# Sort halves of a graph kernel built in two steps each, and a GpSimd drain ahead of the last scatters

## Chip, cores and metric

The kernel runs on one core of a Trainium2 chip. The metric is the device time of one execution in microseconds (us), lower is better; a comparison is the ratio of the time after to the time before. The engines are named as the profile names them: PE is TensorE (PEld its weight loads), DVE is VectorE, ACT is ScalarE, POOL is GpSimd, SP is SyncE.

## What is computed

A graph layer over 3125 nodes and 53125 edges with 256 features, and then a mixture of 8 experts. Cut to what matters:

```python
h    = layernorm(x) @ weight_l
msgs = edge_weight[:, None] * h[dst]
agg  = segment_sum(msgs, src, 3125)
x    = x + agg + bias_l + layernorm(x) @ weight_r + bias_r
# experts: logits, softmax, argmax; each token to one expert, capacity 489
x    = x + scatter(expert(gather(layernorm(x)))) * probability
```

Each node's row of the sum collects the projected rows `h[dst]` of its edges. The edges do not come in the order of the block of 128 nodes to which their `src` belongs, so the kernel sorts them by block on the chip.

## The kernel before

**Stages.** The nodes form 25 blocks of 128 (`NB`), in 5 groups of 5 (`NG`, `UN`). The edges lie on 125 partitions and are handled in 6 parts, each with a sort of its own (`s` = 0 to 5), of 50 columns for the first and 75 for the others. First the rows of `x` are normalized, projected and stored to `h_rows` in HBM. Then there are 6 rounds: in round `s` the aggregation of sort `s` runs over the 25 blocks (slots `t` = 0 to 24), and on the same engines, in between, the sort of part `s + 1` is made. The sort of part 0 lies beside the projection, ahead of the rounds. The last round (`s` = 5) has no sort beside it but the second layernorm and the router. Then come the 8 experts.

**A sort.** PE puts the records of the edges in order by products with one-hot matrices. The operands are built by DVE: `record_rows` (line 305, a multiplication) writes `at_blk`, for every edge column its six record fields in the columns of the edge's block, and one `tensor_scalar` for each edge column (line 1167) writes `at_rank`, the one-hot of the edge's rank. For each edge column PE makes `SPAN[s]` products of `at_rank` with `at_blk` into `ps_sort` (line 852, 3 for sort 0, 4 for the others). The columns are cut in 5 pieces and each piece in two halves (`halves`): 5 and 5 columns in sort 0, 8 and 7 in the others, so 10 halves for each sort. `build_half` (lines 1159 to 1169) makes one half: it waits until PE has used up the same half of the piece before (`sort_used`), issues one `record_rows` over the whole half and then the one-hots, one for each column. PE follows in `sort_half` (lines 844 to 854): it waits for the record product (`row_ready`) and then for each column's one-hot (`rank_ready`). In the rounds a half is built in the slots of `HALF_SLOTS`: slots 10 to 19 in round 0, slots 5, 6, 7, 9, 10, 11, 13, 14, 16 and 17 in rounds 1 to 4. At the end of a sort DVE takes the tables out (`take_table`), which releases ACT's index copies of the next round.

**A slot of a round.** POOL gathers the rows of `h_rows` for the block by indirect DMAs (line 466), 2 for a block in round 0, 3 in rounds 1 to 4, 4 in round 5, with the last block shorter: 440 in all. It waits for `idx`, which ACT writes (`copy_idx`, line 596) once PE has finished the same block place of the group before (`agg_done`), since the buffer `landed` holds five blocks. PE multiplies the fetched rows with a weighted one-hot (line 872), DVE adds the result to the block (line 1201) and builds the weighted one-hots for the next group (line 1191). The order on DVE in a slot is written out by hand: first the half of the sort, if the slot has one, then the block's addition, then the one-hots of the block that comes five later. On PE it is the block's aggregation and then the half of the sort.

**The end.** Expert `e` ends in two halves of output tiles; POOL scatters each with two indirect DMAs that add to the output (`send`, line 505), after it has waited for `z_ready` from DVE. The scatters of expert 6 and of expert 7 stand behind the loop, in one nest of loops. Then POOL waits for all of them (line 522). At the close of the program every engine drains (line 103) and meets the others.

Of the kernel before, what the change touches and what calls it, by code (L numbers as in the profile page):

```python
# [26 lines left out]
P = 128  # L27
N_NODES, D, F_HID, N_EXP = 3125, 256, 1024, 8
# [5 lines left out]
EP = 125  # L34
EVEN_P = EP - EP % 16
EC = N_EDGES // EP
CC = 75
# [4 lines left out]
NG = NB // UN  # L42
WIDE = (CC - PAD,) + (CC,) * (SC - 1)
PIECES = tuple(w // NG for w in WIDE)
# [5 lines left out]
SPAN = tuple(min(k + 1, NJ) for k in POP)  # L50
# [24 lines left out]
def graph_moe(nc, x, src, dst, edge_weight, weight_l, bias_l, weight_r, bias_r,  # L75
# [27 lines left out]
    with ctx:  # L103
# [196 lines left out]
        def record_rows(eng, first, wide, piece, g, c0, c1, now=False):  # L300

            of = (rec_now[:, bass.ds(g * piece + c0, c1 - c0), None, :] if now else
                  rec[:, bass.ds(first + g * piece + c0, c1 - c0), None, :])

            return eng.tensor_tensor(  # L305
                at_blk[:, c0:c1, :].rearrange("p c (b i) -> p c b i", i=REC),
                in_blk[:, 0:NB * wide].rearrange("p (b c) -> p c b", c=wide)[:, bass.ds(g * piece + c0, c1 - c0), :, None]
                .broadcast_to([EP, c1 - c0, NB, REC]),
                of.broadcast_to([EP, c1 - c0, NB, REC]), ALU.mult)
# [99 lines left out]
        def _(pool):  # L409
# [91 lines left out]
            def send(e, s, h):  # L501
                after(pool, S["z_ready"], 2 * e + (h + 1))
                for t in (2 * h, 2 * h + 1):
                    rows = P if t < NT - 1 else SLOTS - (NT - 1) * P
                    pool.indirect_dma_start(  # L505
                        out, bass.IndirectOffsetOnAxis(ap=row_to[0:rows, s, t:t + 1], axis=0),
                        z_sb[0:rows, t, :], None,
                        bounds_check=N_NODES - 1, oob_is_err=False, compute_op=ALU.add).then_inc(s_out[t], 16)
# [6 lines left out]
            with pool.Fori(0, (N_EXP - 2) // 2) as q:  # L515
                for s in range(2):
                    expert(2 * q + (1 + s), 1 - s)
            for e in range(N_EXP - 2, N_EXP):
                for h in range(2):
                    send(e, e % 2, h)  # L520
            for t in range(NT):
                pool.wait_ge(s_out[t], 16 * N_EXP)

# [255 lines left out]
        def _(pe):  # L779
# [64 lines left out]
            def sort_half(s, h):  # L844

                g, i = h // 2, h % 2
                c0, c1 = halves(PIECES[s])[i]
                pe.wait_ge(S["row_ready"], 2 * (g + s * NG) + (i + 1))
                for c in range(c0, c1):
                    pe.wait_ge(S["rank_ready"], g * PIECES[s] + sum(WIDE[:s]) + (c + 1))  # L850
                    for j in range(SPAN[s]):
                        last = pe.matmul(ps_sort[:, j, 0:LW], lhsT=at_rank[:, c, j * P:(j + 1) * P],  # L852
                                         rhs=at_blk[:, c, :], start=False, stop=False)
                last.then_inc(S["sort_used"], 1)
# [216 lines left out]
        def _(dve):  # L1071
# [87 lines left out]
            def build_half(s, h):  # L1159

                g, i = h // 2, h % 2
                c0, c1 = halves(PIECES[s])[i]
                first = s * CC + (CC - WIDE[s]) + g * PIECES[s]
                dve.wait_ge(S["sort_used"], 2 * (g + s * NG) + (i + 1))
                record_rows(dve, s * CC + (CC - WIDE[s]), WIDE[s], PIECES[s], g, c0, c1, s > 0).then_inc(S["row_ready"], 1)
                for c in range(c0, c1):
                    dve.tensor_scalar(at_rank[:, c, 0:SPAN[s] * P], iota_rank[0:EP, 0:SPAN[s] * P],  # L1167
                                      rank[:, first + c:first + c + 1], None,
                                      ALU.is_equal).then_inc(S["rank_ready"], 1)

            def take_table(Q, at, pop, k):

# [418 lines left out]
```

## Time and profile before

| what | us |
|---|---|
| median of 3 runs before | 878.49 (875.71 to 883.93) |
| the profiled execution | 877.1 |
| its span, first to last instruction | 875.4 |
| DVE busy | 651.9 |
| POOL busy | 528.7 |
| PE busy | 693.1 |
| mean granted PE clock | 0.885 of 2.4 GHz |

The span is 1.7 us shorter than the time of the same execution; sums below are made against these two. A row of a timeline reads: start, duration, engine, line, operation, what it writes and reads, how many merged instructions, and in brackets the idle time of the engine before it with what ended it. Two DVE instructions that follow each other overlap a little, so that the distance from start to start is shorter than the duration.

### The profile page before, as it was taken

The page shows a single profiled execution, that of the slowest core. Times are in us where ns is not written, and L with a number is a line of the kernel's source. Part 1 is how long each engine was busy: PE and PEld are TensorE (multiplying, and loading weights), DVE is VectorE, ACT ScalarE, POOL GpSimd, SP SyncE. Part 2 cuts the span into 40 slices and gives each one's busy share as a digit, 9 for nine tenths or more (in the row PEclk, how much of TensorE's full clock was granted, in tenths as well). Part 3 has the DMA queues.
Part 4 walks back from the last instruction along what each step waited for, and adds up shares of the span by engine and source line. Part 5 has one row for each costly group of instructions (what it writes and reads, how often), then busy time and mean ns, then how long its engine had stood idle before and what let it go on. Part 6 is the DMA issues. An engine that isn't in the chain of part 4 may idle for free.

```text
span 875.4 us, 14278 instructions
## 1 busy us (share of the span) xinstructions
PE 693.1 (79%) x4538; PEld 567.1 (65%) x4538; DVE 651.9 (74%) x1736; ACT 283.9 (32%) x706; POOL 528.7 (60%) x541
## 2 busy tenths in 40 slices
PE   4786885888778865987778856898775999999992
PEld 3573564676557643765456635676663999999991
DVE  5885998898899879988798855576654667776642
ACT  5569651000100010001000001232342666777750
POOL 6007766777777777777777777777703144444422
PEclk9795798799879998999699988877966999999996
DMA  7113322333333333333333345555525345545400
GB/s 231 62 62 93 107 81 86 105 95 100 107 104 97 104 108 103 102 99 107 102 108 98 104 142 166 169 163 163 168 76 143 104 129 136 141 106 126 93 10 8
DMA packets 52144, 96.41 MB, mean 110 GB/s; under 512 B 10404, under 2 KB 34932, under 8 KB 52084
## 3 DMA queue, kind: packets, MB, share of 16 engines
q0 software_dynamic: 27136, 64.67, 27.4%
q1 hardware_dynamic: 24660, 30.71, 10.7%
q8 instruction: 33, 0.54, 0.3%
q10 hardware_dynamic: 288, 0.26, 0.1%
q14 instruction: 27, 0.22, 0.1%
HBM read 83.06 MB, written 13.76 MB: 111 GB/s over the span
## 4 chain that ended last, share of the span: by engine, by line
PE 53%; DVE 30%; issue 8%; DVEq 3%; DMA 2%; POOL 2%; ACT 1%; ACTq 0%; POOLq 0%
PE bank L872 16%; DVE late L1167 7%; PE bank L1012 7%; PE bank L1013 7%; PE bank L1014 7%; PE ps_sort L852 7%; DVE late L305 6%; DVE early L1191 5%; DVE nodes L1201 3%; PE bank L862 2%; PE bank L806 2%; DVE steps L1098 2%; DVE rank L1139 2%; PE bank L864 1%; POOL landed L466 1%
## 5 line engine op out<-in xcount | busy, mean ns | idle before, releaser
L466 POOL DMA_INDIRECT landed<-h_rows,idx x440 | 429.5, 976 | 189.5 <-issue 118.8
L872 PE MATMUL bank<-landed,early 128*128 128x256 f32 x880 | 264.1, 448 | 78.3 <-issue 50.4
L872 PEld LDWEIGHTS bank<-landed,early 128*128 128x128 f32 x880 | 182.5, 220 | 133.4 <-issue 81.2
L596 ACT ACTIVATE idx<-t_dst 128x3 uint32 (+4 forms) x150 | 30.2, 203 | 430.1 <-PE bank L872 430.0
L852 PE MATMUL ps_sort<-late 125*128 125x150 bf16 x1650 | 123.3, 230 | 30.7 <-DVE late L1167 30.4
L852 PEld LDWEIGHTS ps_sort<-late 125*128 125x128 bf16 x1650 | 109.3, 98 | 53.5 <-DVE late L305 43.9
L1201 DVE TENSOR_TENSOR nodes<-nodes,bank 128x256 f32<-128x256 f32 x150 | 61.9, 413 | 91.9 <-PE bank L872 90.9
L1167 DVE TENSOR_SCALAR late<-iota_rank,rank 125x512 bf16<-125x512 f16 (+1 forms) x425 | 124.2, 360 | 0.0
L1191 DVE TENSOR_SCALAR early<-iota_node,t_src,t_w 128x128 f32<-128x128 f32 x400 | 115.2, 356 | 0.0
L490 POOL DMA_INDIRECT landed<-norm_rows,row_from x32 | 33.9, 1059 | 109.6 <-ACT row_from L721 59.5
L1533 DVE TENSOR_TENSOR hid<-early,hid 128x490 fp32r<-128x490 f32 x64 | 42.6, 666 | 47.5 <-ACT early L742 47.4
L505 POOL DMA_INDIRECT out_dram<-nodes,row_to x32 | 52.0, 1624 | 33.7 <-DVE nodes L1527 23.1
L305 DVE TENSOR_TENSOR late<-steps,bank 125x1200 bf16<-125x1200 bf16 (+1 forms) x50 | 65.7, 1315 | 0.0
L1012 PE MATMUL bank<-xnT,w_parts 128*128 128x490 f32 x128 | 49.8, 389 | 1.9 <-issue 1.9
L1013 PE MATMUL bank<-xnT,w_parts 128*128 128x490 f32 x128 | 49.7, 388 | 0.0
L1014 PE MATMUL bank<-xnT,w_parts 128*128 128x490 f32 x128 | 49.6, 387 | 0.0
L741 ACT ACTIVATE hid<-bank,b_cols 128x490 fp32r<-128x490 f32 x64 | 43.0, 671 | 12.4 <-PE bank L1014 7.2
L742 ACT ACTIVATE early<-bank,b_cols 128x490 f32<-128x490 f32 x64 | 42.5, 664 | 0.0
L1013 PE MATMUL bank<-w_parts_nodes,hid 128*128 128x256 f32 x128 | 36.3, 283 | 0.0
L1014 PE MATMUL bank<-w_parts_nodes,hid 128*128 128x256 f32 x128 | 36.3, 283 | 0.0
L1012 PE MATMUL bank<-w_parts_nodes,hid 128*128 128x256 f32 x128 | 36.3, 283 | 0.0
L1013 PE MATMUL bank<-w_parts_steps,hid 128*128 128x256 f32 x128 | 36.0, 281 | 0.0
(203 smaller groups left out, 1092.3 us busy)
## 6 DMA issues: line engine op xcount, KB each, us to landing
late<-in_L_ffn_w_dram SPq DMA_DIRECT2D x16, 1024.0 KB, 5.3
landed<-h_rows,idx POOLq DMA_INDIRECT x440
h_rows<-early SPq DMA_DIRECT2D x5, 640.0 KB, 3.4
norm_rows<-early SPq DMA_DIRECT2D x5, 640.0 KB, 3.6
nodes<-in_x_dram SPq DMA_DIRECT2D x4, 640.0 KB, 6.6
out_dram<-nodes SPq DMA_DIRECT2D x4, 640.0 KB
nodes<-in_x_dram SPq DMA_DIRECT2D x1, 512.0 KB
out_dram<-nodes SPq DMA_DIRECT2D x1, 512.0 KB
```

The costliest lines, as they stand in the source:

```text
L305: return eng.tensor_tensor(at_blk[:, c0:c1, :].rearrange("p c (b i) -> p c b i", i=REC), in_blk[:, 0:NB * wide].rearrange("p (b c) -> p c ...
L466: pool.indirect_dma_start(fetched[:, u * NJ + j, :], None, h_rows, bass.IndirectOffsetOnAxis(ap=idx[:, u, j:j + 1], axis=0)).then_inc(Q["f ...
L505: pool.indirect_dma_start(out, bass.IndirectOffsetOnAxis(ap=row_to[0:rows, s, t:t + 1], axis=0), z_sb[0:rows, t, :], None, bounds_check=N_ ...
L741: act.activation(hid[:, 0, f, 0:EVEN], b(UP[f])[:, 0:EVEN], ACT.Relu, bias=bias_f)
L852: last = pe.matmul(ps_sort[:, j, 0:LW], lhsT=at_rank[:, c, j * P:(j + 1) * P], rhs=at_blk[:, c, :], start=False, stop=False)
L872: last = pe.matmul(b(AG[u])[:, 0:D], lhsT=hot[:, u * NJ + j, :], rhs=fetched[:, u * NJ + j, :], start=(j == 0 and own is None), stop=(j == ...
L1012: pe.matmul(outp, lhsT=left(0), rhs=right(0), start=first, stop=False)
L1013: pe.matmul(outp, lhsT=left(0), rhs=right(1), start=False, stop=False)
L1014: return pe.matmul(outp, lhsT=left(1), rhs=right(0), start=False, stop=last)
L1167: dve.tensor_scalar(at_rank[:, c, 0:SPAN[s] * P], iota_rank[0:EP, 0:SPAN[s] * P], rank[:, first + c:first + c + 1], None, ALU.is_equal).th ...
L1191: last = dve.tensor_scalar(hot[:, u * NJ + j, :], iota_node[:, :], t_src[:, bass.ds(at + (u * pop + j), 1)], t_w[:, bass.ds(at + (u * pop ...
L1201: dve.tensor_tensor(acc[:, g * UN + u, :], acc[:, g * UN + u, :], b(AG[u])[:, 0:D], ALU.add).then_inc(Q["acc_added"], 1)
```

## The change

Each half is built in two steps. The columns of a half are cut at `mid`, the upper middle: 8 columns become 4 and 4, 7 become 4 and 3, 5 become 3 and 2. For each step there is a record product over its columns and then its one-hots. The record product no longer signals `row_ready`, and PE no longer waits for it in `sort_half`; it waits for the one-hots alone, which DVE issues behind the product of their step. And POOL executes one `drain` between the scatters of expert 6 and those of expert 7.

```diff
@@ block.gpsimd
-            for e in range(N_EXP - 2, N_EXP):
-                for h in range(2):
-                    send(e, e % 2, h)
+            for h in range(2):
+                send(N_EXP - 2, 0, h)
+            pool.drain()
+            for h in range(2):
+                send(N_EXP - 1, 1, h)
@@ sort_half, block.tensor
-                pe.wait_ge(S["row_ready"], 2 * (g + s * NG) + (i + 1))
@@ build_half, block.vector
-                record_rows(dve, s * CC + (CC - WIDE[s]), WIDE[s], PIECES[s], g, c0, c1, s > 0).then_inc(S["row_ready"], 1)
-                for c in range(c0, c1):
-                    dve.tensor_scalar(at_rank[:, c, 0:SPAN[s] * P], iota_rank[0:EP, 0:SPAN[s] * P],
-                                      rank[:, first + c:first + c + 1], None,
-                                      ALU.is_equal).then_inc(S["rank_ready"], 1)
+                mid = (c0 + c1 + 1) // 2
+                for m0, m1 in ((c0, mid), (mid, c1)):
+                    record_rows(dve, s * CC + (CC - WIDE[s]), WIDE[s], PIECES[s], g, m0, m1, s > 0)
+                    for c in range(m0, m1):
+                        dve.tensor_scalar(at_rank[:, c, 0:SPAN[s] * P], iota_rank[0:EP, 0:SPAN[s] * P],
+                                          rank[:, first + c:first + c + 1], None,
+                                          ALU.is_equal).then_inc(S["rank_ready"], 1)
```

## Rows read from the trace of the kernel before

**Rows 1.** The page, part 4: the chain that ended last

```profile
PE 53%; DVE 30%; issue 8%; DVEq 3%; DMA 2%; POOL 2%; ACT 1%; ACTq 0%; POOLq 0%
```

**Rows 2.** Windows: rounds 0, 1 and 4; us, busy us and instructions by engine, PE clock, DMA

```profile
66.30:137.20 70.90, 54.68 (x401) 40.74 (x402) 59.27 (x142) 48.88 (x178) 48.37 (x50) 0.81 0.31 92
137.20:232.40 95.20, 74.02 (x487) 57.91 (x485) 84.57 (x233) 8.25 (x37) 72.98 (x73) 0.87 0.34 100
...
420.80:514.10 93.30, 72.34 (x485) 54.21 (x483) 76.09 (x212) 6.81 (x30) 71.05 (x74) 0.91 0.35 103
```

**Rows 3.** The gathers of line 466: durations in ns min/median/max; and the waits of POOL

```profile
L466 POOL DMA_INDIRECT landed<-h_rows,idx x440: 942/946/1997, 66.3 to 636.2; - x147
...
POOL landed L466 <- issue: 118.8, 388, 0.7
POOL landed L466 <- ACT idx L596: 70.7, 52, 48.2
```

**Rows 4.** Timeline, POOL and ACT at the end of round 0

```profile
122.17 1.95 POOL L466 DMA_INDIRECT landed<-h_rows,idx  x1 [1.07 <-ACT idx L596]
...
136.15 0.20 ACT L596 ACTIVATE idx<-t_dst 128x3 uint32<-128x3 f32 x1 [1.52 <-PE bank L872]
...
137.16 0.94 POOL L466 DMA_INDIRECT landed<-h_rows,idx  x1 [2.68 <-ACT idx L596]
```

**Rows 5.** Timeline, ACT and POOL: index copy and first gather of round 1, slot 22

```profile
220.33 0.20 ACT L596 ACTIVATE idx<-t_dst 128x3 uint32 x1 [6.96 <-PE bank L872]
...
223.66 0.95 POOL L466 DMA_INDIRECT landed<-h_rows,idx  x1 [0.30 <-issue]
```

**Rows 6.** The same two of round 4, slot 23

```profile
500.85 0.20 ACT L596 ACTIVATE idx<-t_dst 128x3 uint32 x1 [6.15 <-PE bank L872]
...
509.06 0.94 POOL L466 DMA_INDIRECT landed<-h_rows,idx  x1 [0.30 <-issue]
```

**Rows 7.** Groups by form: DVE's record products and one-hots; busy us, mean ns of one

```profile
L1167 DVE TENSOR_SCALAR late<-iota_rank,rank 125x512 bf16<-125x512 f16 x375 | 112.0, 367 | 0.0
...
L305 DVE TENSOR_TENSOR late<-steps,bank 125x1200 bf16<-125x1200 bf16 x25 | 34.9, 1394 | 0.0
...
L305 DVE TENSOR_TENSOR late<-steps,bank 125x1050 bf16<-125x1050 bf16 x25 | 30.9, 1235 | 0.0
```

**Rows 8.** Timeline, DVE and POOL: a half of 8 columns in round 0

```profile
96.95 1.40 DVE L305 TENSOR_TENSOR late<-steps,bank 125x1200 bf16<-125x1200 bf16 x1
...
98.26 2.42 DVE L1167 TENSOR_SCALAR late<-iota_rank,rank 125x512 bf16<-125x512 f16 x8
...
99.36 0.95 POOL L466 DMA_INDIRECT landed<-h_rows,idx  x1 [0.30 <-issue]
```

**Rows 9.** Timeline, DVE and POOL: a half of 7 columns in round 1; the last long gather

```profile
186.27 1.92 DVE L1167 TENSOR_SCALAR late<-iota_rank,rank 125x512 bf16<-125x512 f16 x7
186.31 2.00 POOL L466 DMA_INDIRECT landed<-h_rows,idx  x1 [0.30 <-issue]
...
188.10 0.41 DVE L1201 TENSOR_TENSOR nodes<-nodes,bank 128x256 f32<-128x256 f32 x1
...
472.75 2.00 POOL L466 DMA_INDIRECT landed<-h_rows,idx  x1 [0.30 <-ACT idx L596]
```

**Rows 10.** Timeline, DVE: the last half of the first sort, 5 columns

```profile
60.72 0.93 DVE L305 TENSOR_TENSOR late<-steps 125x750 bf16<-125x750 bf16 x1
61.57 1.23 DVE L1167 TENSOR_SCALAR late<-iota_rank,rank 125x384 bf16<-125x384 f16 x5
```

**Rows 11.** Timeline of POOL at the end; and line 103, the close (ns, start us)

```profile
845.75 1.54 POOL L505 DMA_INDIRECT out_dram<-nodes,row_to  x1 [0.30 <-issue]
856.61 1.57 POOL L505 DMA_INDIRECT out_dram<-nodes,row_to  x1 [9.33 <-DVE nodes L1527]
...
864.75 1.54 POOL L505 DMA_INDIRECT out_dram<-nodes,row_to  x1 [0.30 <-issue]
...
L103 POOLq DRAIN  x1: 7422/7422/7422, 867.7 to 867.7; - x1
```

## The prediction

> **What bounds the kernel now.** I read the page first, then the windows of the rounds, then the waits of POOL and its timeline beside ACT's. The page's chain gives PE 53% and DVE 30% and POOL 2% [rows 1], and DVE is the busiest engine of round 1 with 84.57 us of 95.20 [rows 2]. That suggests DVE or PE as the bound. POOL's own rows say otherwise. A gather takes 0.946 us at the median [rows 3], and the next one starts 0.30 us after its end [rows 5]: one gather each 1.25 us. Round 4 has 24 x 3 + 1 = 73 gathers, 91.3 us of its 93.3 us; round 1 has as many in 95.2 us [rows 2]. In all, 440 gathers start between 66.3 and 636.2 us, 569.9 us, of which 439 x 1.25 = 549 us are this pace. So POOL sets the length of the rounds, and only about 21 us of them are anything else.
>
> Whether POOL waits is read from the distance between the end of an index copy on ACT and the first gather that needs it. Where POOL is starved this distance is 0.81 us: the copy at 136.15 ends at 136.35, the gather starts at 137.16 [rows 4]. I paired all 150 copies with their gathers in this way. The distance is 0.81 for the last six blocks of round 0, for the first of round 1 and for its slot 5; that is where POOL loses time to DVE, 8 to 9 us in all, with single waits up to 2.68 us [rows 4]. In round 1 the smallest distance behind that is in slots 10 to 23, 3.13 us in slot 22 (220.53 to 223.66) [rows 5]; slot 11 has 2.8 us, before most of the effects below have gathered. In rounds 2 to 4 it is 8.0 us or more (501.05 to 509.06) [rows 6]. The label "ACT idx" on a gather with 0.30 us before it means nothing: an index copy merely ended in that gap.
>
> The rest of POOL's excess is in long gathers. Nine of the 440 take 1.84 to 2.00 us instead of 0.95; they start at 122.17, 180.24, 186.31, 206.26, 263.70, 279.76, 360.05, 384.85 and 472.75 us [rows 3, 4, 9]. Each ends 0.11 to 0.14 us after the end of a run of DVE's one-hots, but for the first one. At 186.31 a gather starts with the run of 7 that began at 186.27 and ended at 188.19; it ends at 188.31 [rows 9]. The runs beside long gathers are the ones without a bubble (1.92 us for 7, 2.18 for 8); where a gather gets through in its usual 0.95 us, the run is longer (2.42 us for 8) [rows 8, 9]. So in some runs POOL is shut out until the run ends.
>
> The tail has a row of its own: POOL's last scatter ends at 866.3, and then POOL's closing drain takes 7.42 us, from 867.7 to 875.1, with every other engine done [rows 11].
>
> **Record products.** The change adds 60 record products, one for each half, and no columns. A product of 8 columns takes 1.394 us, of 7 1.235, so 0.159 us a column and 0.12 us fixed [rows 7]. From start to start, 8 columns take 1.31 us (96.95 to 98.26), which leaves 1.31 - 8 x 0.159 = 0.04 us fixed [rows 8]; the 5 columns of the first sort 0.85 us, 0.06 fixed [rows 10]. No row shows two products in one half. Bounds: 0.04 us below, 0.37 us above, the duration of a whole one-hot [rows 7]. I take 0.10 us, near the product's own two values. Where it is on the path:
> - First sort: the last five halves follow each other on DVE, ahead of the first table. The first five have gaps in which DVE waits for PE. 5 x 0.10 = +0.5 us.
> - Sort 1, in round 0: all ten halves lie end to end on DVE, and POOL is starved behind them. 10 x 0.10 = +1.0 us.
> - Sorts 2 to 5: hidden under POOL's pace, as long as the distances hold; ten halves take 1.0 us of the 3.13 - 0.81 = 2.3 us in round 1, and of 7 us later.
>
> **PE's missing wait and earlier start.** PE can begin after 4 columns' product, some 4 x 0.159 = 0.64 us sooner, but it ends with DVE's last one-hot all the same, and that is not earlier. I take 0; bounds +0.1 and -0.5 us a half in round 1, where PE runs a half late, none elsewhere.
>
> **Shorter runs of one-hots.** A run of 8 becomes two of 4 with a product between. 8 take 2.18 us, so 4 take about 1.1. A gather that is shut out from the start of a run should end 0.12 us after 1.1, so 1.2 us after the run's start instead of 2.3: it loses 0.2 us at most instead of 1.0. Of the nine, the one in round 0 lies where POOL waits anyway: 0. Three lie in round 1, 3.1 us; but there POOL can gain only what is left of its distance, 2.3 - 1.0 = 1.3 us, before slot 22 starves it: -1.3 us. Five lie in rounds 2 to 4, with 5.0 us together; less 0.2 each, -4.0 us. All of these pass on to the end, because POOL paces round 5 as well. What is late next is the index copy, and DVE behind it; with 7 us of room in rounds 2 to 4 it does not become so. Bounds: 0 if a gather is shut out over the product too, -8 us if PE's earlier start frees round 1 fully.
>
> Why shut out: the Trainium skill, "SBUF — State Buffer", section "Who interferes with whom", says that DVE's `tensor_scalar` in a mode that uses two ports and GpSimd exclude each other for a whole instruction, and its section on the bandwidth intuition gives the release as about 115 ns after DVE's end; the trace's 0.11 to 0.14 us agrees. But by "a whole instruction" the wait could not pass one one-hot, and a run's length would not matter; the rows show waits over a run of seven. Taken to the letter this rule says that splitting a run wins nothing, and it is the second rival below.
>
> **The drain.** The added drain comes when POOL has issued the scatters of expert 6, at 847.3 us, and POOL's next work starts at 856.61, released by DVE: 9.3 us of idle time [rows 11]. A drain as long as the closing one, 7.42 us, is hidden there. No row shows what the closing drain's length depends on. If it works off something left by the 504 indirect DMAs, 15 ns for each, the added one takes over 500 of them, and the closing one keeps 4. If it is a fixed price of every drain behind DMAs, nothing changes. Bounds: 0 and -7.4 us. The DMAs themselves were done before it began, since the waits of line 522 come first; an idle engine with 7.42 us of work speaks for something that has piled up. I take 0.8 us for what remains, so -6.6 us.
>
> **Sum.** +0.5 + 1.0 - 1.3 - 4.0 - 6.6 = -10.4 us; 877.1 - 10.4 = 866.7 us. The median of the runs before is 878.49, 1.4 us above the profiled execution; against it the forecast is -1.3%.
>
> **The rivals.**
> - *The closing drain stays.* Speaks for it: it is one row only, and nothing shows that it grows. Without its term: 877.1 + 1.5 - 5.3 = 873.3 us.
> - *The long gathers stay, the drain helps.* POOL could be shut out across the product, or as often again in the second run. Against it: in rows 9 the release came at the first instruction that is no one-hot. 877.1 + 1.5 - 6.6 = 872.0 us.
> - *Neither.* Both gains are absent and the products cost their 1.5 us: 878.6 us.
> - *Slower: the products are dear.* Each costs a one-hot's whole duration, 0.37 us, on DVE where DVE paces POOL: first sort 5 x 0.37 = 1.8, round 0 10 x 0.37 = 3.7, round 1 3.7 less the 2.3 us of room = 1.4 us. With neither gain, 877.1 + 6.9 = 884.0 us. It decides from a price at which 15 products cost more than what is won, so only with both gains missing or small; against it speak the 0.04 and 0.06 us of rows 8 and 10.
>
> **How the numbers follow.** Forecast 0.38, drain stays 0.25, long gathers stay 0.15, neither 0.13, slower 0.09. A measurement of this kernel tells about 1%, here 8.8 us, from no change. Faster by over 1% means under 869.7 us: most of the forecast's case (its own range is 862 to 870) and a little of the first two rivals, 0.41. Slower by over 1% needs 887: part of the last, 0.06. The rest, 0.53, is within 1%. The range of 8 in 10 reaches from 861.5 to 879, which takes in the first four cases.
>
> **What would show it.** Right: 120 record products at line 305 (600 and 450 elements wide, 450 and 300 in the first sort); no gather above some 1.3 us; rounds 2 to 4 at 92 to 93 us; POOL's closing drain near 1 us and a drain of some 7 us behind 847 us of the old scale. Wrong: gathers of 2 us still there, or many of 1.3 us; distances from index copy to gather of 0.81 us in rounds 2 to 4; a closing drain of 7 us; a start-to-start distance of two steps that exceeds that of one by over 0.2 us.

## The result, and the profile after

The median after is 865.18 us (863.22 to 865.63, 4 runs), beside 879.49 us (875.71 to 883.93, 4 runs) of the kernel before; the ratio is 0.984 with a 95% interval of 0.9805 to 0.9875. The profiled execution took 865.63 us with a span of 863.9 us, so it is 11.5 us shorter than the one of before (877.1 and 875.4).

The page of the kernel after, parts 1 and 4 (busy us, share of the span, instructions; the chain that ended last):

```profile
PE 689.7 (80%) x4538; PEld 560.4 (65%) x4538; DVE 653.7 (76%) x1796; ACT 284.2 (33%) x706; POOL 520.8 (60%) x541
...
PE 50%; DVE 35%; issue 7%; DVEq 3%; DMA 2%; ACT 1%; POOL 1%; ACTq 0%; POOLq 0%
```

DVE does 1.8 us more work and POOL 7.9 us less, 7.4 of which will be found in the gathers of rounds 1 to 4. In the chain POOL has gone from 2% to 1% [rows 1]; where the time went it does not say. The gathers say it. Line 466 of the kernel after, durations in ns, and POOL's waits in round 1, after and then before:

```profile
L466 POOL DMA_INDIRECT landed<-h_rows,idx x440: 940/947/1315, 66.5 to 630.7; - x147
...
POOL landed L466 <- issue: 21.0, 69, 0.3
POOL landed L466 <- ACT idx L598: 3.9, 4, 3.0
```

```profile
POOL landed L466 <- issue: 19.2, 63, 0.3
POOL landed L466 <- ACT idx L596: 5.4, 10, 2.7
```

The median gather is the same as before [rows 3] and the longest has fallen from 1997 to 1315 ns. The two wait tables differ only in labels: 24.9 us after and 24.6 us before, nearly all of it the 0.30 us behind each gather. So POOL did not wait less; its gathers are shorter. What each gather took beyond 0.95 us, added up over rounds 1 to 4, I call the excess below: 10.6 us before, 3.2 us after. (The expectations quoted below have some of these sums 0.1 us off.)

The windows of rounds 0 to 4, with the same columns as [rows 2]:

```profile
66.50:138.30 71.80, 56.14 (x401) 40.67 (x402) 60.68 (x152) 49.09 (x178) 47.20 (x50) 0.81 0.30 91
138.30:230.80 92.50, 73.65 (x485) 56.51 (x484) 82.49 (x237) 7.43 (x34) 70.25 (x74) 0.87 0.34 103
...
322.70:415.90 93.20, 72.09 (x491) 54.29 (x492) 81.92 (x233) 7.19 (x32) 70.67 (x74) 0.95 0.35 105
415.90:508.10 92.20, 69.57 (x485) 51.64 (x483) 77.33 (x223) 6.81 (x30) 69.96 (x74) 0.96 0.35 105
```

Round 0 is 0.9 us longer, and round 1 is 92.5 us instead of 95.2. For rounds 2 and 3 the kernel before has these windows:

```profile
232.40:326.00 93.60, 73.20 (x486) 55.88 (x486) 83.86 (x229) 7.50 (x33) 71.39 (x73) 0.89 0.35 103
326.00:420.80 94.80, 70.54 (x491) 55.07 (x492) 81.70 (x222) 7.19 (x32) 72.26 (x74) 0.95 0.35 103
```

By the first gathers of the rounds the change is +0.23 us up to round 0, +0.87 in round 0, -2.74 in round 1, -4.38 in rounds 2 to 4 together. The granted clock of rounds 0, 1 and 3 is the same in both kernels (0.81, 0.87, 0.95), so these differences are not the clock's; in rounds 2 and 4 it is 0.05 higher after, where PE does not set the pace.

One half of 8 columns in round 0, on DVE, to be laid beside [rows 8]:

```profile
96.95 0.77 DVE L305 TENSOR_TENSOR late<-steps,bank 125x600 bf16<-125x600 bf16 x1
97.64 1.26 DVE L1170 TENSOR_SCALAR late<-iota_rank,rank 125x512 bf16<-125x512 f16 x4
98.82 0.77 DVE L305 TENSOR_TENSOR late<-steps,bank 125x600 bf16<-125x600 bf16 x1
99.51 1.38 DVE L1170 TENSOR_SCALAR late<-iota_rank,rank 125x512 bf16<-125x512 f16 x4
100.81 0.40 DVE L1204 TENSOR_TENSOR nodes<-nodes,bank 128x256 f32<-128x256 f32 x1
```

The products take 0.69 us from start to start, two of them 1.38 instead of 1.31 us for one. At the half of round 1 whose one-hots shut out the long gather of [rows 9], gathers now pass in 0.95 and 0.99 us, and none lasts to a run's end:

```profile
186.19 0.78 DVE L305 TENSOR_TENSOR late<-steps,bank 125x600 bf16<-125x600 bf16 x1
186.63 0.99 POOL L466 DMA_INDIRECT landed<-h_rows,idx  x1 [0.30 <-issue]
186.88 1.14 DVE L1170 TENSOR_SCALAR late<-iota_rank,rank 125x512 bf16<-125x512 f16 x4
...
187.92 0.95 POOL L466 DMA_INDIRECT landed<-h_rows,idx  x1 [0.30 <-issue]
187.93 0.62 DVE L305 TENSOR_TENSOR late<-steps,bank 125x450 bf16<-125x450 bf16 x1
188.46 1.04 DVE L1170 TENSOR_SCALAR late<-iota_rank,rank 125x512 bf16<-125x512 f16 x3
```

The tail, POOL's timeline and the two drains (ns, start us), to be laid beside [rows 11]:

```profile
841.63 1.54 POOL L505 DMA_INDIRECT out_dram<-nodes,row_to  x1 [0.30 <-issue]
852.51 1.58 POOL L505 DMA_INDIRECT out_dram<-nodes,row_to  x1 [9.34 <-DVE nodes L1530]
...
860.34 1.54 POOL L505 DMA_INDIRECT out_dram<-nodes,row_to  x1 [0.30 <-issue]
...
L520 POOLq DRAIN  x1: 10471/10471/10471, 839.8 to 839.8; - x1
...
L103 POOLq DRAIN  x1: 376/376/376, 863.3 to 863.3; - x1
```

The closing drain fell from 7.42 to 0.38 us. The added one is recorded from 839.8 us, while two scatters ahead of it are still to run: the record of a drain begins before the engine has done the work ahead of it. It ended at 850.28, 7.11 us beyond the end of the last of these scatters (841.63 + 1.54 = 843.17), and POOL's next work came at 852.51. So 2.2 us of the cover are left.

### The profile page after: what moved, and what is told of

The parts are those of the page before. It is cut to its first block, busy times and chain, and to the rows that moved or that the text cites. A ratio compares the mean times of both kernels' runs of the same rounds, so it can differ in the third digit from the quotient of the medians.

```text
span 863.9 us, 14279 instructions
## 1 busy us (share of the span) xinstructions
PE 689.7 (80%) x4538; PEld 560.4 (65%) x4538; DVE 653.7 (76%) x1796; ACT 284.2 (33%) x706; POOL 520.8 (60%) x541
## 4 chain that ended last, share of the span: by engine, by line
PE 50%; DVE 35%; issue 7%; DVEq 3%; DMA 2%; ACT 1%; POOL 1%; ACTq 0%; POOLq 0%
PE bank L873 14%; DVE late L1170 9%; PE bank L1013 7%; PE bank L1014 7%; PE bank L1015 7%; DVE late L305 6%; DVE early L1194 6%; PE ps_sort L853 5%; DVE nodes L1204 3%; PE bank L863 2%; DVE steps L1099 2%; DVE rank L1140 2%; PE bank L865 1%; PE bank L808 1%; DMA landed<-h_rows,idx 1%
## 5 line engine op out<-in xcount | busy, mean ns | idle before, releaser
L466 POOL DMA_INDIRECT landed<-h_rows,idx x440 | 421.7, 959 | 191.3 <-issue 120.4
L873 PE MATMUL bank<-landed,early 128*128 128x256 f32 x880 | 253.2, 435 | 76.3 <-issue 46.9
L873 PEld LDWEIGHTS bank<-landed,early 128*128 128x128 f32 x880 | 178.3, 214 | 126.1 <-issue 70.5
L853 PE MATMUL ps_sort<-late 125*128 125x150 bf16 x1650 | 132.0, 231 | 30.7 <-DVE late L1170 29.7
L1170 DVE TENSOR_SCALAR late<-iota_rank,rank 125x512 bf16<-125x512 f16 (+1 forms) x425 | 129.3, 363 | 0.0
L305 DVE TENSOR_TENSOR late<-steps,bank 125x600 bf16<-125x600 bf16 x100 | 73.0, 730 | 0.0
```

What stands on the lines that cost most here:

```text
L305: return eng.tensor_tensor(at_blk[:, c0:c1, :].rearrange("p c (b i) -> p c b i", i=REC), in_blk[:, 0:NB * wide].rearrange("p (b c) -> p c ...
L466: pool.indirect_dma_start(fetched[:, u * NJ + j, :], None, h_rows, bass.IndirectOffsetOnAxis(ap=idx[:, u, j:j + 1], axis=0)).then_inc(Q["f ...
L873: last = pe.matmul(b(AG[u])[:, 0:D], lhsT=hot[:, u * NJ + j, :], rhs=fetched[:, u * NJ + j, :], start=(j == 0 and own is None), stop=(j == ...
```

## The experiments

The theory: a run of back-to-back one-hots shuts POOL out until the run ends, and the second product ends the run early; the drain works off, under cover, what the DMAs have left behind. The rivals: it is PE's missing wait, or the drain alone, or only one of the two parts. All times are medians with the range of their runs, all ratios against the kernel before on the same chip, and a profile rests on one execution each. The kernel before was run again beside each set of experiments, with medians of 876.24, 880.20, 875.60 and 877.55 us, so kernels of different sets are compared by ratio.

**e1: the split without the drain.** The kernel after, less this line:

```diff
-            pool.drain()
```

> The changed kernel without the added GpSimd drain. If the two parts are independent, as the prediction has them: the closing drain of GpSimd is back at 7.4 us (it was 0.38 with the added drain), no gather above 1.4 us, time 865.2 + 7.0 = 872 us, which is 0.8% under the kernel before. Rival, that the drain also helps elsewhere: the time is above 874 us.

Measured: 872.05 us (870.32 to 873.82) against 876.24 (874.00 to 879.79), ratio 0.9954 (0.9938 to 0.9971), so -4.2 us where the four terms of the prediction add up to -3.8. The closing drain took 7422 ns, as before. The longest gather took 1302 ns, the excess of rounds 1 to 4 is 3.5 us. The split gives its gain by itself.

**e2: the drain without the split.** The kernel before, with this line between the scatters of expert 6 and of expert 7:

```diff
+            pool.drain()
```

> The kernel before with only the added drain. Independent parts: closing drain about 0.4 us, 879.5 - 7.0 = 872.4 us, and some nine gathers of 1.8 to 2.0 us as in the profile before. Rival, that the long gathers were an accident of that one execution: none or one or two here, and rounds 2 to 4 shorter by some 4 us than in the profile before.

Measured: 870.45 us (868.65 to 870.93), ratio 0.993 (0.9914 to 0.9946), -5.8 us; the added drain ended 7.10 us beyond the last scatter ahead of it, the closing one took 376 ns. Line 466 of this kernel:

```profile
L466 POOL DMA_INDIRECT landed<-h_rows,idx x440: 940/946/2199, 66.0 to 634.1; - x147
```

Eight gathers took 1.88 to 2.20 us, seven of them in rounds 1 to 4, where the excess is 9.8 us. The long gathers belong to the unbroken runs and not to one unlucky execution; how many there are does change with the execution (5 in e8 and 2 in e4 below, both with unbroken runs). Each part brings a gain by itself. Their ratios multiply to 0.988; the whole has 0.984 here and 0.982 below, on other chips. That is some 4 us more for the two together than the sum of each alone, at the edge of the intervals. The changed kernels fit each other better than that: e1 less the 7.05 us of the drain is 865.0 us, e2 less the 4.2 us of the split 866.3, and the kernel after has 865.18 and 864.01. What differs is the kernel before beside them, 876.24 us on the chip of e1 and e2, 879.49 and 880.20 on the others. Why it differs stays open.

**e3: two products, but the one-hots in one run.** The kernel before without PE's wait, and with both products ahead of all one-hots; no drain:

```diff
-                pe.wait_ge(S["row_ready"], 2 * (g + s * NG) + (i + 1))
...
-                record_rows(dve, s * CC + (CC - WIDE[s]), WIDE[s], PIECES[s], g, c0, c1, s > 0).then_inc(S["row_ready"], 1)
+                mid = (c0 + c1 + 1) // 2
+                for m0, m1 in ((c0, mid), (mid, c1)):
+                    record_rows(dve, s * CC + (CC - WIDE[s]), WIDE[s], PIECES[s], g, m0, m1, s > 0)
```

> The split without the drain, but both record products of a half are issued first and then all its one-hots in one unbroken run: as many instructions as the split, the run as long as before. If a break in the run of one-hots is what lets GpSimd in: several gathers of 1.8 to 2.0 us again, the rounds as long as before, 879.5 + 1.5 = about 881 us. Rival, that the gain came with the missing PE wait, the shorter products or a shift in time: no gather above 1.4 us and about 872 us.

Measured: 878.34 us (871.69 to 881.09), ratio 1.0011 (0.9987 to 1.0034). The same instructions as in e1 in another order, and the whole gain is gone. Its timeline, DVE and POOL, at a half of 8 columns in round 1:

```profile
191.63 0.77 DVE L305 TENSOR_TENSOR late<-steps,bank 125x600 bf16<-125x600 bf16 x1
192.32 2.18 DVE L1169 TENSOR_SCALAR late<-iota_rank,rank 125x512 bf16<-125x512 f16 x8
192.61 2.01 POOL L466 DMA_INDIRECT landed<-h_rows,idx  x1 [0.30 <-issue]
194.42 0.40 DVE L1203 TENSOR_TENSOR nodes<-nodes,bank 128x256 f32<-128x256 f32 x1
```

The gather ends at 194.62, 0.12 us after the run (192.32 + 2.18 = 194.50), just as in [rows 9]. Eight gathers are long, the excess is 11.1 us. So it is the break in the run that matters here; the number of products and PE's missing wait alone bring nothing. One more thing differs between e1 and e3: in e1 PE can start a half one product (0.69 us) earlier. The table behind the last experiment leaves that nothing to explain in rounds 1 to 4.

**e4: a drain behind every round and every expert.** The kernel before with the drain of e2 (line 523 here), and three more at lines 475, 485 and 516:

```diff
                 gathers(S, s * NG + (NG - 1), POP[s], TAIL[s])
+                pool.drain()
...
             gathers(S, SC * NG - 1, POP[SC - 1], TAIL[SC - 1])
+            pool.drain()
...
                 send(e - 1, 1 - s, 1)
+                pool.drain()
```

> The kernel before with the added drain and one more GpSimd drain behind the gathers of each round, and one in each expert behind its scatters, to read how long a drain takes by what lies between it and the last one. Theory, that it works off something left by each indirect DMA (15 ns for each, from 7.42 us for 504): about 0.7 us behind round 0 (49 DMAs), 1.1 behind rounds 1 to 4 (73 or 74), 1.5 behind round 5 (98), 0.1 to 0.4 us in the experts (8 or 16 DMAs). Rival, a price by elapsed time since the last drain (7.42 us in 867): 1.2, 0.8 (each round of 94 us), 1.0 and 0.2 us. Second rival, a fixed price of the first drain behind a long pause, whatever lies between (code that must be fetched): 7 us each time.

Measured: 895.67 us in its one run, with five of the drains in the open, behind rounds in which POOL sets the pace. The gathers ahead of three of the drains, and the drains by line:

```profile
133.43 1.07 POOL L466 DMA_INDIRECT landed<-h_rows,idx  x1 [1.68 <-ACT idx L601]
...
661.77 0.95 POOL L466 DMA_INDIRECT landed<-h_rows,idx  x1 [0.30 <-issue]
...
871.70 1.54 POOL L507 DMA_INDIRECT out_dram<-nodes,row_to  x1 [0.30 <-issue]
```

```profile
L475 POOLq DRAIN  x5: 6138/15932/17777, 133.2 to 521.4; - x5
...
L485 POOLq DRAIN  x1: 22585/22585/22585, 648.2 to 648.2; - x1
...
L523 POOLq DRAIN  x1: 4352/4352/4352, 870.2 to 870.2; - x1
```

The duration alone misleads, since the record begins early. The end counts: 133.22 + 6.14 = 139.36, 4.85 us beyond the last of 49 gathers; 648.20 + 22.58 = 670.78, 8.07 beyond the last of 98; 870.23 + 4.35 = 874.58, 1.34 beyond the last of 4 scatters. The others: 6.02 us three times behind 73 gathers and 6.10 behind 74, 1.82 behind 16 DMAs, 1.5 to 2.5 behind 8. From 49 to 98 DMAs that is 3.2 us for 49, 0.066 us each, and 0.08 us for one more at 73. The 15 ns of the prediction are refuted, and so is a fixed price.

**The kernel after, once more**, on the chip of the next three.

> The changed kernel again, beside the next three on one chip. Sum of the two parts as run alone (-4.2 and -5.8 us against 876.2): 866.2 us if before is 876.2 here. No gather above 1.4 us, closing drain 0.38 us, as in its first profile; were the long gathers absent there by accident, some are here.

Measured: 864.01 us (862.03 to 866.88) against 880.20, ratio 0.9822 (0.9795 to 0.985). Excess 5.0 us, longest gather 1461 ns: the gathers of one kernel differ by 2 us between executions. The three longest (1421 to 1461 ns) began 0.16 to 0.20 us ahead of a run of four one-hots and ended 0.12 us after it, so a short run shuts POOL out as well, only for less time.

**e5: a short pause in the run.** The kernel before with the drain, and one operation of a single element in the middle of each run:

```diff
                 for c in range(c0, c1):
                     ...
+                    if c + 1 == (c0 + c1 + 1) // 2:
+                        dve.tensor_tensor(pause[:, 1 + 10 * s + h:2 + 10 * s + h], pause[:, 0:1], pause[:, 0:1], ALU.max)
```

> The kernel with the added drain only, and in the middle of each half's one-hots one DVE operation on a single element (0.14 us long in the profile before, about 0.1 us from start to start); one record product for each half as before. If any operation that is no one-hot lets GpSimd in: no gather above 1.4 us and the same time as the changed kernel, within 1 us. Rival, that the break must be as long as a record product (0.7 us): long gathers remain and the time is that of the drain alone, 870.5 us, or above.

Measured: 878.95 us (876.09 to 884.83), ratio 1.0001 (0.998 to 1.0023), some 6 us worse than the drain alone (0.993). Timeline, DVE and POOL, in round 0 and then in round 1:

```profile
117.78 2.39 POOL L467 DMA_INDIRECT landed<-h_rows,idx  x1 [0.30 <-issue]
118.07 1.12 DVE L1171 TENSOR_SCALAR late<-iota_rank,rank 125x512 bf16<-125x512 f16 x4
...
119.12 0.14 DVE L1175 TENSOR_TENSOR pause<-pause 1x1 f32<-1x1 f32 x1
119.19 0.86 DVE L1171 TENSOR_SCALAR late<-iota_rank,rank 125x512 bf16<-125x512 f16 x3
...
191.62 1.61 POOL L467 DMA_INDIRECT landed<-h_rows,idx  x1 [0.31 <-issue]
191.99 1.12 DVE L1171 TENSOR_SCALAR late<-iota_rank,rank 125x512 bf16<-125x512 f16 x4
193.04 0.14 DVE L1175 TENSOR_TENSOR pause<-pause 1x1 f32<-1x1 f32 x1
193.11 1.12 DVE L1171 TENSOR_SCALAR late<-iota_rank,rank 125x512 bf16<-125x512 f16 x4
```

The first gather lasts across the pause and ends at 120.17, 0.12 us after the second run. The break is 0.07 us long (119.12 to 119.19). The second gather ends at 193.23, 0.12 us after the first run and well inside the second one: here the same 0.07 us let POOL in. Twelve gathers took 1.5 to 2.85 us. Six of them ended 0.12 to 0.21 us after the first run, through the pause, and two, of 2.39 and 2.85 us, only 0.12 us after the second. The excess is 16.8 us. So a short operation of another kind lets POOL in at some times and not at others; that a break must be longer than the 0.11 to 0.14 us of a release does not follow.

**e6: sorts 0 and 1 unsplit.** The kernel after, but where the split costs and POOL gains nothing:

```diff
-                for m0, m1 in ((c0, mid), (mid, c1)):
+                for m0, m1 in ((c0, mid), (mid, c1)) if s > 1 else ((c0, c1),):
```

> The changed kernel with the halves of sorts 0 and 1 in one step, those of sorts 2 to 5 in two. If the added products cost what the prediction says where DVE paces POOL (0.5 us in sort 0, 1.0 us in sort 1; measured +0.87 us over round 0) and no long gather matters there: 1.0 to 1.5 us faster than the changed kernel, the first gather of round 1 some 1 us earlier. Rival, that the products cost nothing on the path: the same time as the changed kernel.

Measured: 865.19 us (863.78 to 866.71), ratio 0.9839 (0.9811 to 0.9867), no faster than the 864.01 beside it. In its profile round 0 took 71.27 us, against 71.75 and 71.51 us in the two of the kernel after; it also had a gather of 2.02 us in round 0. The first gather of round 1 came at 136.90 us, 1.4 and 1.5 us earlier than in those two; but in e1 and e11, which split these sorts too, it came at 137.33 and 136.92 us. The 1 us that the products cost there can't be won back in a way that shows.

**e7: a longer break that costs nothing.** With the drain, product whole, and the slot's block addition moved into the middle of the run:

```diff
-            def build_half(s, h):
+            def build_half(s, h, between=None):
...
+                    if between is not None and c + 1 == (c0 + c1 + 1) // 2:
+                        between()
...
-                    build_half(s, HALF_SLOTS[s].index(t))
+                    build_half(s, HALF_SLOTS[s].index(t), lambda: add_now(s - 1, t))
...
-                add_block(S, g + s * NG, g, u)
+                if t not in HALF_SLOTS[s + 1]:
+                    add_block(S, g + s * NG, g, u)
```

> The kernel with the added drain only, one record product for each half, and the addition of the slot's block (line 1201, 0.41 us, needed anyway) put in the middle of the half's one-hots for sorts 1 to 5: a break that adds no instruction. If the break alone matters: no gather above 1.4 us, round 0 as long as before the change, and 1 to 1.5 us faster than the changed kernel. Rival: the addition waits for PE inside the half, DVE idles there, and round 1 grows by over 1 us, so that it is no faster than the changed kernel.

Measured: 868.85 us (865.17 to 871.84), ratio 0.9875 (0.9844 to 0.9906). No gather took over 1423 ns, so a break of 0.33 us ends a lockout too. But 38 gathers took more than 1.05 us, and the excess is 10.6 us: the 1 us lockouts are replaced by many of 0.1 to 0.5 us. A break in the run is not enough to give the split's gain.

**e9: the next half's product in the middle.** With the drain; the break is now 1.3 us, and no operation is added (`start_half` holds the wait for `sort_used` and the record product):

```diff
+                if s == 0 or h == 0:
+                    start_half(s, h)
                 for c in range(c0, c1):
                     ...
+                    if s > 0 and h + 1 < 2 * NG and c + 1 == (c0 + c1 + 1) // 2:
+                        start_half(s, h + 1)
```

> The kernel with the added drain only, and the whole record product of the next half issued in the middle of this half's one-hots (sorts 1 to 5): no added operation, a break of 1.2 to 1.3 us where the pause of one element broke for 0.07, the block's addition for 0.33 and the split's second product for 0.69 us. The gathers of rounds 1 to 4 took 10.6 us in all above 0.95 us each in the kernel before, 16.8 with the pause, 10.7 with the addition, 3.1 and 5.0 with the split. If only the length of the break counts: 5 us or less here, round 0 about 1 us shorter than in the changed kernel, 1 to 2 us faster than it in all. Rival, that shorter products or more, smaller steps did it: 8 us or more, and the time is that of the drain alone, 0.7% to 1.1% under the kernel before.

Measured: 875.56 us (867.69 to 877.45) against 875.60, ratio 0.9988 (0.9963 to 1.0013). I had expected a gain, and this fell. Its timeline, DVE and POOL:

```profile
191.78 0.85 DVE L1202 TENSOR_SCALAR early<-iota_node,t_src,t_w 128x128 f32<-128x128 f32 x3
192.12 1.67 POOL L466 DMA_INDIRECT landed<-h_rows,idx  x1 [0.30 <-issue]
192.54 1.13 DVE L1176 TENSOR_SCALAR late<-iota_rank,rank 125x512 bf16<-125x512 f16 x4
193.59 1.24 DVE L305 TENSOR_TENSOR late<-steps,bank 125x1050 bf16<-125x1050 bf16 x1
```

With the product gone from the head of the half, the weighted one-hots of the block before adjoin the half's first run: 7 operations from 191.78 to 193.67. The gather starts 0.34 us into them and ends at 193.79, 0.12 us after them. So a run may be made of two kinds of one-hots, and a product at the head of a half is a break as well. Thirteen gathers took 1.43 to 2.22 us, and each ended 0.12 or 0.13 us after such a mixed run: ten beside 7 operations and three, the 2.2 us ones, beside 10, where the 7 one-hots of the last half of a sort, which has no product in its middle, follow 3 weighted ones. The excess is 14.1 us, above the 8 us of the rival, and more than the 10.6 us of the kernel before. The break was moved and not added, and the time is worse than that of the drain alone.

**e8: a drain behind the gathers alone.** The kernel before, with:

```diff
             gathers(S, SC * NG - 1, POP[SC - 1], TAIL[SC - 1])
+            pool.drain()
```

> The kernel before with one GpSimd drain behind the last gather of round 5, where GpSimd then waits some 27 us for the experts' rows, and none near the end: 64 DMAs are left for the closing drain. By the prediction's 15 ns for each DMA the closing drain takes 0.9 us and the kernel gains 6.5 us. By the drains placed often (4.85 us behind 49 DMAs, 6.0 behind 73, 8.1 behind 98, but 7.1 behind 500) it grows by some 0.08 us for each up to about 100 and no further: some 5.5 us for 64, a gain of 2 us.

Measured: 874.25 us (870.88 to 877.16), ratio 0.9986 (0.9959 to 1.0012). The drains:

```profile
L484 POOLq DRAIN  x1: 15942/15942/15942, 622.8 to 622.8; - x1
...
L103 POOLq DRAIN  x1: 5284/5284/5284, 868.7 to 868.7; - x1
```

The closing drain, with 64 DMAs since the last one and POOL idle before it, took 5.28 us: 0.08 us each. 15 ns each would have given 1 us, and growth with everything since the start 7.4. Nor is it the time that has passed: 229.9 us lay between these two drains, 82.2 us ahead of one of e4's that took 6.02. The added one stood behind 440 gathers and ended 4.20 us beyond the last of them (638.78 against 634.59), less than behind 98. So the price rises by 0.07 to 0.08 us a DMA to about 8 us at 98, and does not go on rising; behind hundreds it was 4.20 (440), 7.11 (500) and 7.42 us (504, with POOL idle before it). A store of bounded length that is worked off on the way, in pieces, would look like this; no run shows that it is one. The halves of e8 are unbroken, and its gathers show what an execution can do by chance: five of 1.88 to 2.20 us, none of them in round 1, an excess of 7.3 us.

**e10: the addition between the two steps.** The kernel after, with the block's addition ahead of the second product, so that the break is longer, and the half's last run now adjoins the weighted one-hots:

```diff
                 for m0, m1 in ((c0, mid), (mid, c1)):
+                    if between is not None and m0 == mid:
+                        between()
...
-                add_block(S, g + s * NG, g, u)
+                if t not in HALF_SLOTS[s + 1]:
+                    add_block(S, g + s * NG, g, u)
```

> The changed kernel with nothing added or taken away: in the slots with a half the block's addition (line 1204) stands in front of the half's second record product instead of behind the last one-hots. What follows the last 4 one-hots are then the 3 weighted one-hots, which are tensor_scalar on SBUF too: one run of 7 (1.9 us), where the changed kernel has runs of 4, 4 and 3. Theory, that what counts is the longest unbroken run of such operations on DVE, whatever they build (it would explain why the addition in between and the product ahead did not help: both left 3 weighted one-hots against 4 one-hots): gathers of 1.4 to 2.0 us are back and those of rounds 1 to 4 take 8 us or more in all above 0.95 us each, the time 3 us or more above the changed kernel's 0.982 of the kernel before. Rival, that only a break within the half's one-hots counts: 3 to 5 us above, time as the changed kernel.

Measured: 870.53 us (867.03 to 873.16) against 877.55, ratio 0.9921 (0.9897 to 0.9945): worse than the kernel after. But not by its gathers, of which the longest took 1275 ns, with an excess of 3.4 us. POOL's waits in round 1:

```profile
POOL landed L466 <- issue: 19.4, 63, 0.5
POOL landed L466 <- ACT idx L598: 8.4, 10, 3.0
```

Together 27.8 us instead of 24.9: POOL was starved in slots 15, 16, 17, 20 and 23 there and in two of round 2. The addition now stands in front of half of the one-hots, and so do its wait for PE and what follows. A length of adjoining one-hots was not enough to predict long gathers, so the reading of e9 is not confirmed as a rule.

**e11: three steps from sort 3 on.** The kernel after, where DVE has room:

```diff
-                mid = (c0 + c1 + 1) // 2
-                for m0, m1 in ((c0, mid), (mid, c1)):
+                n = 3 if s > 2 else 2
+                cuts = [c0 + -(-(c1 - c0) * k // n) for k in range(n + 1)]
+                for m0, m1 in zip(cuts, cuts[1:]):
```

> The changed kernel with the halves of sorts 3 to 5 (built in rounds 2 to 4, where GpSimd is 5 us and more ahead of being starved) in three steps of 3, 3 and 2 or 3, 2 and 2 columns, the others in two as before. By the theory of the runs: no gather above 1.3 us in rounds 2 to 4 and 1 to 2 us less above 0.95 us in them than the changed kernel's 1.9 and 3.4 us, so up to 1.5 us faster. Rival, that DVE's 30 more products (0.1 us each) starve GpSimd or that nothing is left to win: the same time or slower.

Measured: 865.77 us (865.43 to 866.00), ratio 0.986 (0.9836 to 0.9884). The excess of rounds 2 to 4 is 2.8 us, beside 2.0 and 3.5 in the two profiles of the kernel after. Two steps already take what there is. In round 0, where its halves are in two steps, three gathers took 1.44 to 1.77 us, each held until 0.12 or 0.13 us after a run of four one-hots: the split makes lockouts shorter and does not end them all. No kernel tried was faster than the one after by more than a measurement tells.

**All kernels side by side.** The length of round 1 and of rounds 2 to 4 (first gather to first gather, us), the excess of their gathers, and what is left without it:

| kernel | round 1 | excess | rest | rounds 2 to 4 | excess | rest |
|---|---|---|---|---|---|---|
| before | 95.25 | 3.94 | 91.3 | 281.66 | 6.65 | 275.0 |
| e2, drain only | 93.51 | 2.22 | 91.3 | 282.70 | 7.56 | 275.1 |
| e3, products first | 95.64 | 4.28 | 91.4 | 281.97 | 6.78 | 275.2 |
| e8, drain after gathers | 92.59 | 1.15 | 91.4 | 281.36 | 6.17 | 275.2 |
| e5, short pause | 95.80 | 4.47 | 91.3 | 287.64 | 12.33 | 275.3 |
| e9, product ahead | 95.07 | 3.72 | 91.4 | 285.60 | 10.36 | 275.2 |
| e7, addition between | 93.95 | 2.57 | 91.4 | 283.38 | 8.03 | 275.4 |
| e1, split only | 92.53 | 1.17 | 91.4 | 277.64 | 2.37 | 275.3 |
| after | 92.51 | 1.15 | 91.4 | 277.29 | 2.03 | 275.3 |
| after, once more | 92.90 | 1.55 | 91.4 | 278.71 | 3.46 | 275.3 |
| e10, addition moved | 95.45 | 1.15 | 94.3 | 278.23 | 2.27 | 276.0 |

The rest is the same within 0.4 us in all rows but e10's (and e6 and e11 agree with them); e4 has a drain in each round and is left out. So in rounds 1 to 4 these kernels differ by what their gathers took too long and by nothing else: neither the added products nor PE's earlier start shows in these lengths. Only where POOL is starved, as in e10, does something else count.

It also matters when a gather starts. In the five profiles with unbroken runs (before, e2, e3, e4, e8) 81 gathers start within 0.5 us of the start of a run of 7 or 8 one-hots, and 28 of them took over 1.4 us. Of the 448 others that start in such a run, or less than 0.6 us ahead of one, 4 did, all in round 0. So the same kernel gets more or fewer long gathers by how the two engines fall against each other.

## Why the prediction was right

The forecast was 866.7 us with -10.4 us against the profiled execution; it came to -11.5, and the median of 865.18 lies in the range. The mechanisms were right in kind. That the sum is so close is in part luck: round 1 gave 1.4 us more than forecast, and two stretches that the change does not touch took 1.6 us more. The longer of these, from the last gather to the end of the last scatter, took 227.2 to 232.7 us in the fourteen profiles. Term by term, from the distances between the first gathers of the rounds:

| step of the prediction | forecast us | measured us |
|---|---|---|
| first sort, 5 products | +0.5 | +0.23 |
| round 0, 10 products | +1.0 | +0.87 |
| round 1 | -1.3 | -2.74 |
| rounds 2 to 4 | -4.0 | -4.38 |
| round 5 up to its last block | 0 | +0.55 |
| from there to the last scatter's end | 0 | +1.06 |
| closing drain | -6.6 | -7.05 |

- **Products.** The ten halves of sort 1 took 37.16 us before and 38.33 after, 0.12 us for each added product; taken were 0.10, and the rival of 0.37 is gone. From the first product's start to the last one-hot's end they took 37.2 to 37.7 us in five profiles with whole halves and 38.1 to 38.4 in four with the split, 0.08 us a product on average. In the first sort, from the first one-hot of the sixth half to the end of the last, it is 10.53 us before and 10.98 after, 0.09 us for each of five products, so the +0.5 was right; the +0.23 of the table is no measure of it, since the first gather came anywhere from 65.25 to 67.43 us. Nor is the +0.87 of round 0 sharp: it took 70.2 to 71.5 us with whole halves (before, e2, e6, e7, e8) and 70.3 to 72.1 with the split (after, twice, e1, e10, e11). The rows of before had shown 0.04 fixed, and 2 x 0.69 - 1.31 = 0.07 is what a product adds by itself.
- **Round 1** was mis-sized. The step said that POOL can gain only the room of slot 22 (2.3 us) less ten products (1.0 us), so 1.3 us of the 3.1 in its long gathers. It gained 2.74 us, and its excess fell by 2.8: the room took next to nothing away. The room was right in kind: POOL's distances fell to 0.85 us in slot 20 and 0.81 in slot 23, so DVE and PE are now on the edge there. At slot 23 the distance was 3.33 us before, which leaves 2.5 us down to 0.81. But the products did not eat it, since the copies came no later. The copy of slot 23 came 87.74 us after that of slot 0 before, 87.49 in the kernel after. With whole products it came after 87.42 us in e2 and 87.59 in e8, with the split after 87.90 us in the second profile of the kernel after; a cost of 1.0 us does not show. The plainest row is e8, which has whole products and had no long gather in round 1: its round took 92.59 us, as the split kernel's, with distances of 0.84 and 0.81 us in the same two slots. Whether the term "PE's missing wait and earlier start", set at 0 with a bound of -0.5 us a half, pays for the products is not separated: e3, where PE can't start early, has 87.88 us, which lies within what one kernel shows.
- **The distances.** "In rounds 2 to 4 it is 8.0 us or more" holds but for the first blocks of round 2: its slot 0 had 4.08 us before and has 1.57 after. It did not become the bound.
- **Long gathers.** The mechanism held: e3 against e1 shows that the break of the split does it, 7.4 us of excess went in this pair of profiles, and rounds 2 to 4 took 277.3 to 278.7 us in six profiles with the split and 281.4 to 282.7 in four with unbroken runs (before, e2, e3, e8). The prediction's form was too simple, though. A run shuts POOL out only sometimes, and mostly gathers that start early in it; a short pause lets POOL in only sometimes (e5); and which break leaves many small waits behind (e7) and which few (e1, e10) it could not have told. That stays open. The Trainium skill, "SBUF — State Buffer", section "Who interferes with whom", has the exclusion last for a whole instruction. One one-hot takes 0.37 us [rows 7], and the trace shows a gather held across seven of them, for 2.00 us instead of 0.95 [rows 9], and in e9 until the end of ten, for 2.22 us; by the rule's letter the split would have brought nothing.
- **The drain.** The right sum from a wrong price. "Something that has piled up" was right, "15 ns for each" of 504 was not: it is 0.07 to 0.08 us for each DMA up to 98, and no more than about 8 us in all (e4, e8); what it is behind hundreds (4.20, 7.11, 7.42 us) no run explains. Behind 4 scatters with POOL idle before it, the closing drain takes 0.38 us, by which the gain is 7.05 and not 6.6.
- **The rivals.** "The closing drain stays" and "neither" are out by e2, "the long gathers stay" by e1, "the products are dear" by their rows.

## What to carry to other kernels

Where POOL sets the pace, look for its instructions that take twice their median, and at what DVE issued back to back beside them: a product of 0.7 us in the middle of the run freed them here, an operation of 0.07 us made it worse, a break that is taken from one place to another joins two runs there (e9), and what is moved may bring its own wait (e10). Count such instructions over several executions, since their number changes by chance (9, 8, 8, 5 and 2 with unbroken runs). The chain and the busy shares named PE and DVE; only pairing each gather with its release showed that POOL was the bound. If POOL issues many indirect DMAs, a drain placed in its idle time shortly before the end takes the closing one off the end, as long as few DMAs follow it: 64 cost 5.28 us again.

## What the runs showed of the hardware that was not expected

- A drain on POOL behind indirect DMAs took 1.34 us beyond the last of 4, 4.85 us behind 49, 6.02 behind 73, 8.07 behind 98, but 4.20 behind 440 gathers. With POOL idle before it, it took 0.38 us behind 4, 5.28 behind 64 and 7.42 behind 504.
- A drain's record starts before the work ahead of it has ended, by up to 14.5 us (648.20 to 662.72 in e4).
- A break of 0.07 us between two runs of one-hots let POOL in for six long gathers, which ended 0.12 to 0.21 us after the first run, and not for two others, which lasted 2.39 and 2.85 us; the latter is the longest of all kernels (e5).
- A gather that starts within 0.5 us of the start of an unbroken run of 7 or 8 one-hots was long in 28 of 81 cases, one that starts at another time beside it in 4 of 448. In split kernels gathers that began 0.16 to 0.20 us ahead of a run of four were held until 0.12 us after it.
- A lockout can extend over one-hots of two different kinds and tiles (e9), and yet not each such run has one (e10).
